# Two gated cross-attention layers on one sequence per core: all stages by 128 tokens in one written order

## The chip, the cores and the metric

One Trainium2 chip, all 8 cores, one sequence of the batch per core; the cores exchange nothing. The metric is the device time of the slowest core in microseconds (us). Engines: PE (TensorE, matmuls and transposes), DVE (VectorE), ACT (ScalarE), POOL (GpSimd), SP (its queue issues loads).

## What is computed

Per core `x` is 256 tokens x 128 features and `ctx` 256 x 128; 16 heads of width 8.

```
x = x + tanh(g_xattn[0]) * causal_softmax_attention(layernorm(x), ctx, ctx)      # no projections
x = x + tanh(g_ffn[0])   * (fp8_quantised(layernorm(x)) @ W8.T + bias)
x = x + tanh(g_xattn[1]) * attention_with_relative_bias(layernorm(x) @ wq, ctx @ wk, ctx @ wv) @ wo
x = x + tanh(g_ffn[1])   * sum over the top 2 of 8 experts of gate_e * silu(x' @ w1[e]) * (x' @ w3[e])   # x' = layernorm(x)
```

Every row of 128 features is normalised and quantised by itself, so all but the attention keys and values (which come from `ctx` alone) can be done for any 128 tokens apart from the other 128.

## The kernel before, in words

The core holds its 256 tokens as two chunks `c` of 128 tokens on the partitions (`NT` = 2). Each engine has a program written by hand; semaphores couple them. Each engine runs its own program strictly in order.

An attention layer goes in two passes. The fp32 queries and keys are split in three bf16 parts, which stand in slots of `qx` and `kx`; PE transposes them (`turn_piece`, L911; copies into `qA` and `kS`), and a **first pass** (`first_pass`, L931) makes scores with queries on the partitions, of which DVE takes the row maximum (`maxima`, L697: 28 reductions of 128x512 from PSUM, 12 in layer 0 and 16 in layer 1). The maxima become a further row of the queries (`turn_maxima`, `qB`), so that the **second pass** (`second_pass`, L972) makes transposed scores less the maximum; ACT takes the exponential (`exponentials`, L359). In layer 0 POOL masks the diagonal blocks (L550); in layer 1 the exponentials are multiplied by exp(bias), a 128x512 product per head: nine heads on POOL (L569), the seven of `DVE_HEADS` on DVE (L826). PE sums the values (`values`, L986), DVE or ACT copy (`o`), PE transposes back, and DVE divides (`heads_out`, L704).

The order around the change is set by two lists sorted by written times, `ORDER0` and `ORDER1` (`order_of_layer0`, L59, and `order_of_layer1`, L95). Between and behind them stand plain code stretches, each over both chunks before the next starts:

- L744 to L807 on DVE, the **path between layers**: `x1`, its statistics, the distance from the mean, the scale, five fp8 steps, `x2`, its statistics, and the new queries in three parts. Most steps are a pair, one instruction for each chunk; scalars per token are one instruction for both.
- L1099 to L1136 on PE: w1, w3, wq and wg are multiplied by the centring matrix, the fp8 product, two transposes, the query projection; blank matmuls (`keep_warm`, L1052) fill gaps.
- behind layer 1: output projection, logits, gates, and the experts in four steps `t`, chunk 0 in t = 0, 1 and chunk 1 in t = 2, 3 (`expert_products`, L1166). Chunk 0 is weighted and summed on POOL (L585, L588, L591), chunk 1 on PE with diagonal matrices (`expert_sum`, L1172; diagonals from ACT, L475).

PSUM banks in layer 1: first pass three (`pS[0]`, `pS[1]`, `pX[1]`), second pass two (`pE`). The bias table `ebias` is spread by four loads of 768 KB from a small DRAM table, written once ACT has made `dist`; all are issued by SP (L337 to L342), behind w1 and w3 (1 MB, L333 and L334).

Of the kernel before, what the change touches and what calls it, by code (L numbers as in the profile page):

```python
# [56 lines left out]

def order_of_layer0():  # L59

    at = {("table turn",): -9.0, ("table",): -8.5, ("distances",): 0.2, ("write",): 0.25, ("k1",): -7.05, ("k1 out",): -5.8, ("q rest",): -4.94}
    for i in range(PIECES):
        at["K", i] = -8.0 + 0.1 * i
        at["Q", i] = (-5.0, -4.9, 0.5, 3.2)[i]
        at["Q out", i] = (-4.95, 0.5, 2.1, 6.2)[i]
        for k in range(2):
            at["K out", i, k] = (-7.0 + k, -4.6 + 0.05 * k, 0.3 + 0.1 * k, 6.5 + 1.0 * k)[i]
    at["q high", 0], at["q high", 1], at["gates",] = -6.5, -4.9, 2.6
    at["k1 high",], at["v0",], at["k1 rest",], at["k1 middle",], at["k1 low",] = 8.2, 7.0, 12.1, 12.3, 12.6
    for n in range(UNITS0):  # L70
        at["first", n] = n
    for p in range(NP):
        at["max", p] = max(last_unit(p) + 3.05, 1.5 * p + 4.05)
        at["stack", p] = at["max", p] - 0.55
        for h in (2 * p, 2 * p + 1):
            at["second", h] = at["max", p] + min(1.05 + 0.5 * p, 2.05) + 0.75 * (h % 2)
            at["mask", h] = at["second", h] + 0.5
    for g in range(NG):
        for kb in range(NT):
            at["values", g, kb] = at["second", HG * g + HG - 1] + LAG[g] + 0.5 * kb  # L80
        at["out", g] = at["values", g, 1] + 0.6
    for g in range(NG):

        at["turn", g] = at["second", H - 1] + 0.3 + 0.01 * g if g < EARLY else at["values", NG - 1, 1] + 0.3 + 0.01 * g
# [1143 lines left out]
```

## Time and profile before

| | us |
|---|---|
| median of 2 runs (77.5 to 77.82) | 77.66 |
| the profiled execution | 77.8 |
| its span on the slowest core, first to last instruction | 76.1 |
| the other cores' spans | 74.9 to 75.8 |
| busy in the span: PE / DVE / ACT / POOL | 63.5 / 63.6 / 47.1 / 36.0 |

The profile covers one execution; busy time is the union of an engine's instructions. Of the 77.8 us, 1.7 lie outside the span. A duration runs from an instruction's start to its end; two independent instructions in a row overlap a little (a maximum lasts 0.69 and the next starts 0.60 later).

### The profile page before, as it was taken

The numbers are of one execution on the slowest core, as the hardware profiler recorded it, in microseconds if no ns is written. First come the engines' busy times: TensorE is split into PE (matmuls) and PEld (weight loads), VectorE is DVE, ScalarE is ACT, GpSimd is POOL, SyncE is SP. The second block draws the span as 40 slices with busy tenths as digits, with TensorE's granted clock in tenths as the row PEclk, the third lists the DMA queues.
The fourth block names the chain that finished last, engine by engine and source line by source line (L and its number), as shares of the span: only waits on it lengthen the run. The fifth ranks groups of instructions, "written<-read, shape, count | busy, mean of one in ns | idle before, by whom it ended". The sixth has DMA issues, their size and how long they took to land.

```text
span 76.1 us, 1548 instructions; the slowest of 8 cores (74.9 to 76.1 us)
## 1 busy us (share of the span) xinstructions
PE 63.5 (83%) x508; PEld 35.4 (47%) x508; DVE 63.6 (84%) x180; ACT 47.1 (62%) x106; POOL 36.0 (47%) x65
## 2 busy tenths in 40 slices
PE   2997979897889989998969897795973779999970
PEld 1332835665544665363945543442240358444560
DVE  5578789999999658997597999999999746899980
ACT  3426797499965999984438389649990011395800
POOL 6864182044656760700300079998982000639900
DMA  0840498318979999900000000000000000000002
GB/s 0 173 137 11 89 271 212 102 15 170 126 167 195 210 217 256 296 27 0 0 0 0 0 9 4 0 0 0 0 0 0 0 0 9 0 0 0 4 0 69
DMA packets 6728, 5.27 MB, mean 69 GB/s; under 512 B 1040, under 2 KB 6672, under 8 KB 6720
## 3 DMA queue, kind: packets, MB, share of 16 engines
q1 hardware_dynamic: 6448, 5.04, 30.0%
q10 hardware_dynamic: 272, 0.13, 0.6%
q8 instruction: 4, 0.07, 0.4%
q14 instruction: 4, 0.03, 0.1%
HBM read 5.01 MB, written 0.16 MB: 68 GB/s over the span
## 4 chain that ended last, share of the span: by engine, by line
PE 37%; DVE 33%; ACT 16%; DMA 4%; issue 4%; POOL 1%; ACTq 0%; DVEq 0%
DVE qx L697 12%; DVE probs L826 12%; ACT kS L352 9%; PE pO L1010 5%; DMA ctxn<-ctx_n 4%; PE pS L1170 4%; ACT probs L365 3%; PE pO L1178 3%; PE pE L979 3%; PE pX L1170 2%; PE pE L1170 2%; PE pE L1109 1%; DVE kx L640 1%; PE pE L917 1%; PE pX L1094 1%
## 5 line engine op out<-in xcount | busy, mean ns | idle before, releaser
L365 ACT ACTIVATE probs<-pE 128x384 f32<-128x384 f32 (+1 forms) x32 | 16.9, 546 | 5.7 <-PE pE L981 2.7
L569 POOL TENSOR_TENSOR probs<-probs,ebias 128x512 f32<-128x512 f32 x9 | 12.6, 1417 | 7.6 <-ACT probs L365 7.5
L697 DVE TENSOR_REDUCE qx<-pS 128x2 bf16<-128x512 f32 (+1 forms) x19 | 12.7, 689 | 0.7 <-PE pS L948 0.6
L550 POOL TENSOR_SCALAR_AFFINE_SELECT probs<-probs 128x256 f32<-128x256 f32 x16 | 6.8, 433 | 8.1 <-ACT probs L365 7.7
L1010 PE MATMUL pO<-probs,vals 128*9 128x256 f32 (+1 forms) x128 | 8.3, 354 | 1.8 <-DVE probs L826 1.6
L979 PE MATMUL pE<-qB,kS 128*128 128x256 bf16 x32 | 8.5, 276 | 1.3 <-ACT probs L365 0.8
L826 DVE TENSOR_TENSOR probs<-probs,ebias 128x512 f32<-128x512 f32 x7 | 9.1, 1340 | 0.0
L1059 PE MATMUL pS<-blank 128*128 128x512 bf16 x12 | 5.3, 632 | 1.4 <-POOL blank L497 1.4
L524 POOL TENSOR_TENSOR rs<-rs,minus_half 128x2 f32<-128x2 f32 x3 | 2.3, 751 | 8.6 <-DVE rs L615 8.6
L697 DVE TENSOR_REDUCE qx<-pX 128x2 bf16<-128x512 f32 x9 | 6.2, 688 | 0.0
L979 PEld LDWEIGHTS pE<-qB,kS 128*128 128x128 bf16 x32 | 3.1, 96 | 5.6 <-ACT probs L365 3.4
L969 PE MATMUL pX<-idb,qx 128*128 128x128 bf16 x32 | 4.4, 220 | 1.0 <-DVE qx L697 0.7
L948 PE MATMUL pS<-kS,qA 128*128 128x256 bf16 x22 | 4.1, 275 | 1.2 <-DVE qx L697 1.1
L352 ACT ACTIVATE kS<-pE 64x512 bf16<-64x512 bf16 x8 | 4.7, 590 | 0.6 <-PE pE L917 0.5
L1010 PEld LDWEIGHTS pO<-probs,vals 128*9 128x9 f32 x128 | 2.4, 89 | 5.0 <-issue 4.1
L981 PE MATMUL pE<-qB,kS 128*128 128x256 bf16 x16 | 4.4, 272 | 0.0
L524 POOL TENSOR_TENSOR rh<-rh,minus_half 128x2 f32<-128x2 f32 x1 | 0.7, 688 | 7.7 <-DVE rh L618 7.7
L469 ACT ACTIVATE th<-pS,rh 128x512 f32<-128x512 f32 x3 | 2.1, 687 | 3.4 <-POOL rh L524 2.4
L969 PEld LDWEIGHTS pX<-idb,qx 128*128 128x128 bf16 x32 | 2.6, 98 | 2.6 <-ACT qB L352 1.8
L1059 PEld LDWEIGHTS pS<-blank 128*128 128x128 bf16 x12 | 1.7, 145 | 4.1 <-issue 2.7
L352 ACT ACTIVATE qB<-pX 128x256 bf16<-128x256 bf16 x8 | 3.0, 379 | 0.9 <-PE pX L969 0.9
L352 ACT ACTIVATE atT<-pO 128x128 f32<-128x128 f32 x1 | 0.3, 277 | 5.3 <-PE pO L1150 5.3
(223 smaller groups left out, 161.1 us busy)
## 6 DMA issues: line engine op xcount, KB each, us to landing
ebias<-bias_by_distance SPq DMA_DIRECT2D x4, 768.0 KB, 12.0
w_s<-w SPq DMA_DIRECT2D x2, 512.0 KB, 7.1
ctxn<-ctx_n ACTq DMA_DIRECT2D x1, 128.0 KB, 3.4
x_s<-x SPq DMA_DIRECT2D x1, 128.0 KB, 2.9
ctxt<-ctx_t SPq DMA_DIRECT2D x1, 128.0 KB, 4.3
out<-y SPq DMA_DIRECT2D x2, 64.0 KB, 1.5
wk_s<-wk SPq DMA_DIRECT2D x1, 64.0 KB, 4.1
wv_s<-wv SPq DMA_DIRECT2D x1, 64.0 KB, 3.8
```

The costliest lines, as they stand in the source:

```text
L352: nc.scalar.activation(dst, src, ACT.Copy).then_inc(sems[sem], 1)
L365: nc.scalar.activation(probs[layer][:, g % PB, j, :], pE[h % 2][:, 0:n], ACT.Exp, scale=1.0 if layer else SCALE).then_inc(sems[f"exp{layer ...
L550: pool.affine_select(out=pu, in_=pu, compare_op=ALU.is_ge, fill=0.0, base=0, pattern=[[0, NT], [1, P]], channel_multiplier=-1).then_inc(se ...
L569: pool.tensor_tensor(pu, pu, bias_of(h), ALU.mult).then_inc(sems["pmp1"], 1)
L697: v.tensor_reduce(dst, pS[n % 3][:, :].rearrange("p (n k) -> p n k", k=width), AX.X, ALU.max, negate=True).then_inc(sems[f"max{layer}"], 1)
L826: v.tensor_tensor(pu, pu, bias_of(h), ALU.mult).then_inc(sems["pmv1"], 1)
L969: last = tr(dst[:, c * P:(c + 1) * P], qx[layer][:, n:n + 2, :, :].rearrange("p h s e -> p (h s e)"), idb[:, :])
L979: mm(dst[:, 0:S], k[:, 0:P], q, start=True, stop=True)
L981: last = mm(dst[:, S:2 * S], k[:, P:S], q, start=True, stop=True)
L1010: last = mm(dst, vals[layer][:, kb, HG * g + j, :], src, start=(kb == 0), stop=(kb == NT - 1), skip_group_check=True)
L1059: mm(pS[i % 2][:, :], blank[:, 0:P], blank[:, :], start=True, stop=True)
L1170: mm(bank[:, :], x3T[:, c * P:(c + 1) * P], w[:, cols], start=True, stop=True).then_inc(sems[sem], 1)
```

## The change

One list, `ORDER`, names 416 items in a written sequence (`kind.layer.chunk.unit`), and each engine runs, in that sequence, the items whose home it is (`HOME`, `SHARED`). All items are per 128 tokens: attention too, where a unit is two heads of one chunk, or four in layer 0 for chunk 0, which sees one block of keys. Kinds used below: `F` first pass, `M` maximum, `T`/`B` maxima turned and copied, `G` second pass, `E` exponential, `W` mask or bias, `V` values, `OC` copy of the output, `OT`/`AT` turned heads and division, `kT`/`kc` and `qT`/`qc` keys and queries turned and copied, `x1s`/`xd`/`fp8` the path between layers, `x3`, `lg`, `rank`, `gk`, `h1`/`th`/`si`, `h3`/`ev`, `dg`/`acc` the logits, gates and experts.

- The path between layers of chunk 0 stands among the attention of chunk 1 in layer 0; that of chunk 1 among the attention of chunk 0 in layer 1; the experts of chunk 0 among the end of the attention of chunk 1.
- PSUM is shared out as `S` 2 banks (first pass), `E` 2 (second pass), `O` 1 (values) and `C` 3 (all else).
- DVE takes 4 of the 16 layer 1 bias units, POOL 12. DVE takes over two key copies; eight copies of `B` go from being all DVE's in layer 0 to 4 DVE and 4 ACT.
- w1, w3 and wg are no longer centred: x3 itself is made centred, with `wogc` = centred wo and the centring matrix in place of the identity. The fp8 weight takes 7 steps in place of 9. `keep_warm` is gone (the 12 blank matmuls at the start stay). Both chunks are summed over experts on PE, so ACT makes 16 diagonals in place of 8.
- x and ctx are loaded in two pieces each. w1 and w3 are issued behind the write of the small bias table.

```diff
-def order_of_layer0():
...
-ORDER0, ORDER1 = order_of_layer0(), order_of_layer1()
+ORDER = [tuple(int(p) if p.isdigit() else p for p in item.split(".")) for item in """
...
+W.0.1.1 T.0.1.2 B.0.1.2 G.0.1.2 E.0.1.2 F.0.1.6 OT.0.0.1 G.0.1.3 M.0.1.7 E.0.1.3 W.0.1.2 M.0.1.6 kT.1.0.1 kc.1.0.1.0
+T.0.1.3 AT.0.0.1 W.0.1.3 B.0.1.3 dec.3 G.0.1.5 E.0.1.5 kc.1.0.1.1 V.0.1.0 x1.0 x1b.0 dec.4 G.0.1.4 v1p V.0.1.1 G.0.1.6
...
+SHARED = dict(
+    kc=lambda layer, kb, hf, k: "act" if layer or kb or k == 0 else "dve",
+    qc=lambda layer, c, hf: "act" if layer and hf else "dve",
+    B=lambda layer, c, g: "dve" if quad(layer, c) else "act",
+    OC=lambda layer, c, hf: "act" if layer else "dve",
+    W=lambda layer, c, u: "dve" if layer and u % 4 == 3 else "pool",
+)
...
+BANKS = dict(S=2, E=2, C=3, O=1)
+FAMILY = dict(F="S", G="E", V="O", acc="O")
...
-            load(x_s[:, :, :], x.rearrange("(c p) d -> p c d", p=P), "ldx")
+            for c in range(NT):
+                load(x_s[:, c, :], x[tokens(c), :], f"ldx{c}")
...
+            sp.wait_ge(*done("dist"))
+            load(dist_d, dist[:, :], "distw")
             load(w1_s[:, :, :], w1.rearrange("e i o -> i e o"), "ldw1")
             load(w3_s[:, :, :], w3.rearrange("e i o -> i e o"), "ldw3")
...
+                elif kind == "W":
+                    layer, c, u = at_
+                    pool.wait_ge(sems["table"], TOTAL["table"])
+                    pool.wait_ge(*done("E", *at_))
+                    pool.tensor_tensor(probs[1, c][:, u], probs[1, c][:, u], bias_of(c, u), ALU.mult).then_inc(sems[counter(*item)], 1)
...
+            def take(item, *emptied):
+
+                for sem, k in freed.get(BANK[item], ()):
+                    pe.wait_ge(sem, k)
+                freed[BANK[item]] = emptied
...
+                elif kind == "x3T":
+                    pe.wait_ge(*done("wogc"))
+                    take(item, done("x3c", c))
+                    mm(bank(*item)[:, 0:P], center[:, :], x2T[:, tokens(c)], start=True, stop=False)
+                    pe.wait_ge(*done("aTc", c))
+                    signal(mm(bank(*item)[:, 0:P], wogc[:, :], atT[:, tokens(c)], start=False, stop=True), *item)
```

What this moves, at three places. Names with a number left out are buffers or layers; `qx<-pS` is a maximum, `x<-at` is x1.

DVE at the end of layer 0's attention, before:

```order
L702 COPY o<-pO 128x256
L711 RECIPROCAL rd<-pX 128x8 x2
L714 TENSOR_TENSOR at<-pX,rd 128x64 x2
L745 TENSOR_SCALAR half<-tg 128x1
L748 SCALAR_TENSOR_TENSOR x<-at,tg,x_s 128x128 x2
L609 BN_STATS bn<-x 128x6 x2
L612 BN_AGGR mv<-bn 128x2 x2
L615 TENSOR_SCALAR rs<-mv 128x2
L756 TENSOR_SCALAR d<-x,mv 128x128 x2
```

and DVE at the same step of chunk 0 now:

```order
L710 TENSOR_TENSOR at<-pC,rd 128x64
L700 TENSOR_REDUCE qx<-pS 128x2 x2
L708 RECIPROCAL rd<-pC 128x8
L710 TENSOR_TENSOR at<-pC,rd 128x64
L657 TENSOR_SCALAR mag<-code 128x128
L811 SCALAR_TENSOR_TENSOR x<-at,tg,x_s 128x128
L659 TENSOR_SCALAR fold<-mag 128x128
L609 BN_STATS bn<-x 128x6
L611 BN_AGGR mv<-bn 128x2
L614 TENSOR_SCALAR rs<-mv 128x1
L670 TENSOR_SCALAR d<-x,mv 128x128
```

The pairs are gone: each step is one instruction of one chunk, and the next one needs it.

DVE in layer 1, among its 16 maxima, before:

```order
L697 TENSOR_REDUCE qx<-pX 128x2
L826 TENSOR_TENSOR probs<-probs,ebias 128x512
L697 TENSOR_REDUCE qx<-pS 128x2 x2
L697 TENSOR_REDUCE qx<-pX 128x2
L697 TENSOR_REDUCE qx<-pS 128x2
L826 TENSOR_TENSOR probs<-probs,ebias 128x512
```

and now, where chunk 1's path meets chunk 0's maxima:

```order
L685 TENSOR_TENSOR yq<-yq,mg 128x128
L687 TENSOR_TENSOR qz<-yq,mg 128x128
L700 TENSOR_REDUCE qx<-pS 128x2
L692 SCALAR_TENSOR_TENSOR xsw<-floor,wsc,rs 128x1
L700 TENSOR_REDUCE qx<-pS 128x2
L821 SCALAR_TENSOR_TENSOR x<-pC,xsw,x1b 128x128
L609 BN_STATS bn<-x 128x6
L611 BN_AGGR mv<-bn 128x2
L614 TENSOR_SCALAR rs<-mv 128x1
L700 TENSOR_REDUCE qx<-pS 128x2 x4
L630 TENSOR_SCALAR qx<-pC,rs 128x16x8
```

The maxima of layer 1 now read only the two `pS` banks, and steps of the path stand among them.

PE at the end, before (from the logits on):

```order
L1163 MATMUL pO<-wgc,x3T 128x8 x2
L1170 MATMUL pS<-w1c,x3T 128x512
L1170 MATMUL pE<-w3c,x3T 128x512
L1170 MATMUL pS<-w1c,x3T 128x512
L1170 MATMUL pE<-w3c,x3T 128x512
L1170 MATMUL pX<-w1c,x3T 128x512
L1170 MATMUL pX<-w3c,x3T 128x512
L1170 MATMUL pS<-w1c,x3T 128x512
L1170 MATMUL pE<-w3c,x3T 128x512
L1178 MATMUL pO<-ev,diag 128x128 x8
```

and now:

```order
L1043 MATMUL pC<-w_s,x3T 128x512
L946 MATMUL pO<-probs,vals 9x128 x16
L955 MATMUL pC<-idf,o 128x128 x4
L1049 MATMUL pC<-w_s,x3T 128x512
L1019 MATMUL pC<-idf,at 128x128
L1030 MATMUL pC<-wog,atT 128x128
L1023 MATMUL pC<-x2T,center 128x128
L1025 MATMUL pC<-atT,wogc 128x128
L1058 MATMUL pO<-ev,diag 128x128 x4
L1035 MATMUL pC<-wg_s,x3T 128x8
L1043 MATMUL pS<-w_s,x3T 128x512 x2
L1049 MATMUL pE<-w_s,x3T 128x512
```

Three of chunk 0's four products stand ahead of the last values, the fourth right behind their transposes, and only four are left for chunk 1.

## Rows read from the trace of the kernel before

**Rows 1.** The page: span, and busy time of each engine.
```profile
span 76.1 us, 1548 instructions; the slowest of 8 cores (74.9 to 76.1 us)
...
PE 63.5 (83%) x508; PEld 35.4 (47%) x508; DVE 63.6 (84%) x180; ACT 47.1 (62%) x106; POOL 36.0 (47%) x65
```
**Rows 2.** Busy time by stretch (start:end, length, then each engine's busy time).
```profile
0.00:11.30 11.30, 9.09 (x53) 4.39 (x53) 8.14 (x27) 6.36 (x13) 7.02 (x24) 1.00 0.47 112
11.30:29.40 18.10, 16.48 (x192) 10.31 (x191) 15.80 (x49) 14.58 (x32) 8.57 (x19) 1.00 0.82 164
29.40:40.70 11.30, 10.19 (x64) 6.02 (x63) 9.05 (x43) 7.66 (x20) 2.27 (x4) 1.00 0.25 75
40.70:59.20 18.50, 14.08 (x134) 6.85 (x132) 18.49 (x24) 12.38 (x28) 12.59 (x9) 1.00 0.01 1
59.20:76.10 16.90, 13.62 (x70) 7.86 (x70) 12.17 (x43) 6.10 (x16) 5.52 (x10) 1.00 0.03 9
```
**Rows 3.** The chain that ended last, from 58.6 on (start, length, what).
```profile
58.61 0.61 DVE probs L826
...
59.35 1.09 PE pO L1010 x16
...
60.95 0.45 PE pX L1022 x2
...
62.73 0.68 PE pS L1154 x4
...
64.43 0.96 PE pS L1170 x2
...
66.25 0.86 PE pS L1170 x2
...
71.56 2.18 PE pO L1178 x16
...
73.77 0.35 DVE y L896
```
**Rows 4.** Groups by line on DVE, shapes apart (count, busy us, mean ns).
```profile
L826 DVE TENSOR_TENSOR probs<-probs,ebias 128x512 f32<-128x512 f32 x7 | 9.1, 1340 | 0.0
...
L685 DVE COPY qB<-pX 128x256 bf16<-128x256 bf16 x8 | 2.3, 285 | 0.1
...
L609 DVE BATCH_NORM_STATS2 bn<-x 128x6 f32<-128x128 f32 x6 | 1.4, 282 | 0.0
L714 DVE TENSOR_TENSOR at<-pX,rd 128x64 f32<-128x64 f32 x8 | 1.4, 220 | 0.0
...
L612 DVE BATCH_NORM_AGGREGATE mv<-bn 128x2 f32<-128x6 f32 x8 | 1.2, 174 | 0.0
```
**Rows 5.** DVE in time order: the first maximum, and a pair of the path.
```profile
11.34 0.69 DVE L697 TENSOR_REDUCE qx<-pS 128x4 bf16<-128x512 f32 x1
...
33.66 0.49 DVE L777 TENSOR_TENSOR qz<-yq,mg 128x128 bf16<-128x128 f32 x2
```
**Rows 6.** Time order in layer 1: maxima on DVE, and PE refilling the bank.
```profile
44.31 1.29 DVE L697 TENSOR_REDUCE qx<-pS 128x2 bf16<-128x512 f32 x2
...
45.06 0.39 PE L948 MATMUL pS<-kS,qA 128*128 128x256 bf16 x2
...
45.51 0.69 DVE L697 TENSOR_REDUCE qx<-pX 128x2 bf16<-128x512 f32 x1
```
**Rows 7.** Single lines: durations ns min/median/max, first and last start.
```profile
L826 DVE TENSOR_TENSOR probs<-probs,ebias x7: 679/1447/1826, 46.1 to 58.5; 128x512 f32<-128x512 f32 x7
...
L569 POOL TENSOR_TENSOR probs<-probs,ebias x9: 1262/1277/1707, 44.3 to 56.0; 128x512 f32<-128x512 f32 x9
...
L780 DVE SCALAR_TENSOR_TENSOR xsw<-xs,w8s_s,rs x1: 218/218/218, 34.1 to 34.1; 128x2 f32<-128x2 f32 x1
```
**Rows 8.** Time order: POOL's bias products, and a small DVE product beside a POOL sum.
```profile
44.29 8.30 POOL L569 TENSOR_TENSOR probs<-probs,ebias 128x512 f32<-128x512 f32 x6 [7.07 <-ACT probs L365]
...
69.34 0.72 POOL L588 TENSOR_TENSOR ev<-ev 128x256 f32<-128x256 f32 x1
69.39 0.69 DVE L880 TENSOR_TENSOR sc<-gr,rsq 128x2 f32<-128x2 f32 x1
```
**Rows 9.** Stretches of 2 us: granted clock and DMA share are the second and third last of a row.
```profile
30.00:32.00 2.00, 1.90 (x5) 0.72 (x5) 1.90 (x10) 1.95 (x6) 1.09 (x2) 1.00 1.03 329
32.00:34.00 2.00, 2.00 (x13) 1.30 (x11) 1.93 (x12) 1.77 (x5) 0.47 (x2) 1.00 0.17 59
...
58.00:60.00 2.00, 0.65 (x12) 0.38 (x16) 2.00 (x8) 0.00 (x0) 0.00 (x0) 1.00 0.00 0
```

More of the change, by code:

```diff
@@ L54, in last_unit @@
-def last_unit(p):
-    return 3 * (p // 2) + 1 + p % 2
-def order_of_layer0():
[L61 to L84, printed above, removed]
-    at["heads", 0], at["heads", 1] = at["out", NG - 1] - 0.01, at["out", NG - 1] + 0.5
-    for i in range(PIECES):
-        at["K1", i] = (17.36, 17.37, 19.1, 19.11)[i]
-        for k in range(2):
-            at["K1 out", i, k] = 18.4 + 0.1 * i + 0.05 * k
-    for i in range(DECODE_STEPS):
-        at["decode", i] = UNITS0 + 0.5 * i
-    return sorted(at, key=at.get)
@@ L890, in _ @@
[L890 to L897 removed]
+                    dve.wait_ge(*done("dec", step - 1))
@@ new lines, in first_pass, with turn_maxima @@
+                signal(last, "F", layer, c, u)
+            def turn_maxima(layer, c, g):
+                take(("T", layer, c, g), done("B", layer, c, g))
+                for u in ((g,) if quad(layer, c) else (2 * g, 2 * g + 1)):
+                    pe.wait_ge(*done("M", layer, c, u))
+                dst = bank_b("T", layer, c, g)
+                for a in range(2):
+                    last = tr(dst[:, a * P:(a + 1) * P], stack_of(qx[layer], c * H + HG * g + 2 * a), idb[:, :])
+                signal(last, "T", layer, c, g)
@@ new lines, in second_pass @@
+            def second_pass(layer, c, u):
+                dst, q, k = bank("G", layer, c, u), qB[layer][:, c], kS[layer]
+                take(("G", layer, c, u), done("E", layer, c, u))
+                pe.wait_ge(*done("B", layer, c, group_of(layer, c, u)))
+                for j, h in enumerate(heads_of(layer, c, u)):
+                    if quad(layer, c):
+                        last = mm(dst[:, j * P:(j + 1) * P], k[:, h, 0:P], q[:, h // 2, :], start=True, stop=True)
+                    else:
+                        for kb in range(NT):
+                            last = mm(dst[:, (2 * j + kb) * P:(2 * j + kb + 1) * P], k[:, h, tokens(kb)], q[:, u, :], start=True, stop=True)
+                signal(last, "G", layer, c, u)
@@ new lines, in turn_heads, with by_token @@
+            def turn_heads(layer, c, hf):
+                pe.wait_ge(*done("OC", layer, c, hf))
+                take(("OT", layer, c, hf), done("AT", layer, c, hf))
+                dst = bank("OT", layer, c, hf)
+                for a in range(2):
+                    last = tr(dst[:, a * P:(a + 1) * P], o[layer][:, c, hf, a * P:(a + 1) * P], idf[:, :])
+                signal(last, "OT", layer, c, hf)
+            def by_token(item, w):
+                for c in range(NT):
+                    last = mm(bank(*item)[:, c * D:(c + 1) * D], ctxt[:, tokens(c)], w[:, :], start=True, stop=True)
+                signal(last, *item)
```

1530 lines of the change are left out of this document (740 added, 790 removed).

## Prediction, written before the changed kernel ran

> **What bounds the kernel now.** I read the page first: DVE and PE are each busy over 80% of the span, ACT 62%, POOL 47% [rows 1]. PE's share says little, since blank matmuls and modelled ends are in it. The busy times by stretch come next, cut where the work changes: up to the first maximum, the attention of layer 0, the path between the layers, the attention of layer 1, the tail [rows 2]. The reader is to see DVE's column. In layer 1's attention it is busy 18.49 of 18.50 us: DVE is the limit there, without a gap. In layer 0 it is busy 15.80 of 18.1, on the path 9.05 of 11.3, in the tail 12.17 of 16.9. So from the first maximum to the last bias product (11.3 to 59.2, 47.9 us) DVE works 43.3 and idles 4.6; the head idles 3.2 and the tail 4.7. The chain that ended last says what holds the tail [rows 3]: PE makes values, transposes, projections, then eight expert products back to back at 0.86 each, then the sum over experts, then y. Both chunks wait for all of it.
>
> The change leaves DVE's kinds of work nearly alone and re-orders them. So I make the sum from three terms: when the first maximum starts, how long DVE takes from there to the last bias product (its work plus its idle time), and the tail behind that. It is made against the profiled execution, span 76.1 and time 77.8 (1.7 outside the span). That run stands 0.14 above the median of 77.66; I leave that out.
>
> **Head.** Before, the first maximum starts at 11.34 [rows 5]. Now DVE does 33 instructions ahead of it, where it did 26: the two key copies taken over, both query copies of chunk 0, and one difference of layer 1's keys are new there. At about 0.42 for a copy and 0.3 for a small product that is some 1.7 more. The loads in halves and some idle time of the 3.2 [rows 2] give back 0.7. First maximum at 12.3, **+1.0**. Bounds: 0 (all hidden in the idle time) to +2.
>
> **DVE's work from there to the last bias product.** It starts from 43.3 and changes by:
> - three bias products fewer (7 to 4) at 1.34 [rows 4]: -4.0
> - four `qB` copies to ACT at 0.285 [rows 4]: -1.1; one more `qA` copy of 0.4; two weight-decoding steps fewer at 0.22: -0.4
> - the division of layer 1's chunk 0 now falls inside: two reciprocals at 0.18 and two products at 0.22 [rows 4]: +0.8
> - x3, its statistics and logits of chunk 0, six instructions of 0.17 to 0.29 [rows 4]: +1.3
> - the path by chunks. A pair such as L777 took 0.49 for two [rows 5], since independent instructions overlap. Now each waits for the one ahead of it: 0.28 and a gap of 0.03. For 14 pairs that is 14 x 0.1 = 1.4. Six scalar steps that served both chunks now run twice at 0.17: 1.0. Together +2.4
> - key splitting of layer 1, the larger part of it now here: +0.3
>
> That makes 43.0: no less work than before. The change must live on idle time.
>
> **Locks with POOL.** A bias product on DVE takes 0.68 at its fastest and 1.83 at its slowest [rows 7]; the fastest is the last one, when POOL had finished. POOL's own is 1.26 alone and six of them took 8.30, or 1.38 each [rows 8]. A DVE product of two columns took 0.69 beside a POOL sum of 0.72 and both ended together [rows 8]; its like took 0.22 with POOL idle [rows 7]. Maxima read PSUM and hold 0.69 beside the same POOL products. So a DVE instruction with SBUF operands waits for POOL's running one. The Trainium skill (GPSIMD Engine Reference, Specifications) says that GpSimd shares its SBUF interfaces with VectorE, in contention with instructions that have two SBUF inputs or use a 2-port mode. By that rule the change is worse than a count of durations says, and the trace agrees by the 0.69 against 0.22. Before, nearly all that DVE did beside POOL's bias products was maxima. Now some eight small SBUF instructions of chunk 1's path and chunk 0's x3 stand there. I take 0.25 for each, **+2.0**; the bounds are 0 and 8 x 0.47 (0.69 less 0.22) = 3.8.
>
> **DVE's idle time.** Of 4.6, 2.25 stood on the path, where both chunks waited for POOL's power and for PE and ACT round trips. There the other chunk's maxima and copies now stand, so it goes. The 2.3 of layer 0's attention has no reason to go. What is new are gaps from the first pass having two banks, priced as a rival below. I take 2.5; bounds 0.5 and 5.
>
> First maximum 12.3 + 43.0 + 2.0 + 2.5 puts the last bias product's end at 59.8 (before 59.2).
>
> **Is another engine late?** POOL has 12 bias products in place of 9. The first can start when the first maxima of layer 1 have gone round, which by DVE's instructions is about 41. 12 x 1.38 + 0.7 for a power is 17.3, so it ends near 58.5, some 1.3 ahead of DVE. ACT gains eight diagonals at 0.31, four `B` copies and two `o` copies and loses four 128x512 weight copies: near 49 busy, no limit. PE loses the centring of w1 and w3 and the blank matmuls. The bias table had its last bytes at about 32 [rows 9]; 1 MB of w1 and w3 is now ahead of it, which at the 200 to 300 GB/s of these rows adds 3 to 5, so at most 37, ahead of 41.
>
> **Tail.** Before, 16.9 from the last bias product to the end. Now the last values belong to chunk 1 alone. From there to the first expert product took 5.1 (59.35 to 64.43) [rows 3]; with half the values matmuls (0.55 in place of 1.09) and one chunk in place of two at each transposition I take 4.2, and 0.15 ahead of it. Chunk 0's first sum over experts stands in between; eight such matmuls took 2.18 with a wait inside [rows 3], so I take 0.9 for four, and 0.6 of it in view, as a copy on ACT runs beside it. Then four products at 0.86 [rows 3] and chunk 0's second sum: 4.3. Behind the last product: `ev` 0.7, sum 0.9, y and gaps 0.5: 2.1. From y's end (74.12) to the span's end 2.0 as before. Together 13.35, say 13.4, **-3.5**. Bounds 11.5 (the powers and sums hidden) and 15 (each round trip of chunk 1 exposed in full).
>
> Span 59.8 + 13.4 = 73.2, time 73.2 + 1.7 = **74.9 us**, 3.6% under 77.66. A measurement of this kernel can tell about 2% from no change, that is 76.1 and 79.2.
>
> **Rivals.**
> - *DVE at its floor.* Idle time 0.5 in place of 2.5 and locks 0.5 in place of 2.0: span 73.2 - 2.0 - 1.5 = 69.7, time 71.4. For it: in layer 1 before there was no gap at all [rows 2]. Against: the path is now a chain on DVE itself, and its powers go through POOL's queue.
> - *POOL becomes layer 1's limit.* At the slowest row of 1.71 [rows 7] twelve products take 20.5, with the power 21.2 from 41: end 62.2, span 75.6, time 77.3, within 2%. For it: POOL was busy without gap for 8.30 us, and the spare 1.3 is small. Against: 1.71 is the maximum of nine, 1.28 the median.
> - *Two banks starve DVE, and the kernel is slower.* A maximum ends at 45.00 (44.31 + 0.69), PE refills that bank from 45.06 to 45.45 [rows 6]; the next maximum of the same bank could start 0.5 after the release. With two banks DVE has one other maximum, 0.60, to bridge it: a margin of 0.1. PE runs in order, and a second pass unit (0.33), values (0.55) or a transposition standing ahead of the refill breaks it. If every one of the 27 later maxima waits x, the time is 74.9 - 2.5 + 27x: no change at x = 0.2, 2% slower from 0.25 on; at 0.3 it is 80.5. For it: the three-bank kernel has no such wait in layer 1, and C's three banks carry everything else in order. Against: in the new order maxima stand at most four in a row, with other DVE work between.
> - *PE's clock.* The granted clock is 1.00 in each of these stretches, the 2.4 GHz level, even in 58 to 60 where PE is busy 0.65 of 2.0 [rows 9]. Without the blank matmuls PE has longer gaps. At the 1.2 GHz level the last four products would cost 3.4 more: 78.3. The Trainium skill (TensorE: Matmul & The Clock Gate, Part 1) says that the throttled state is the default and that activity releases it, which speaks for this rival; the row of 58 to 60 speaks against.
>
> **How the numbers follow.** Forecast 0.45, floor 0.20, POOL 0.17, two banks 0.13, clock 0.05. The forecast's own range, 73 to 76.9, lies for some four fifths under 76.1. Faster by over 2%: 0.45 x 0.8 + 0.20, about 0.57. Within 2%: the rest of the forecast, POOL, and parts of clock and of two banks, 0.27. Slower: most of two banks and the rest of clock, 0.16. The range of 8 in 10 goes from 71.2, the floor, to 79.2, which holds POOL, the clock and the bank waits up to x = 0.25.
>
> **What would show it.** Right, step by step: first maximum near 12.3; DVE busy near 43 between it and the last bias product, which ends near 59.8; small DVE instructions with SBUF operands in layer 1 lengthened to 0.4 and more while POOL multiplies; the exit from there 13 to 14 us. Wrong: DVE idle over 5 us between first maximum and last bias with PE's first pass named as its releaser (two banks); POOL's products without a gap and PE's values waiting for them while DVE is done (POOL); a granted clock below 1 (clock); or a bias table landing after the first layer 1 exponentials, which would be a step that I have ruled out.

## The result and the profile of the changed kernel

The changed kernel takes 76.95 us (median of 11 runs, 75.78 to 80.55) beside 77.52 (77.5 to 77.83) for the kernel before on the same chip. The ratio is **0.982, 95% interval 0.977 to 0.987**: 1.8% faster, with an interval that reaches from 1.3% to 2.3%; it is half of the 3.6% that I forecast, and inside my range. In some executions the cores of a die run longer at a lower clock, or one core alone does, and the ratio leaves those out: it counts four of the 11 runs (75.78 to 76.87) and not the profiled one (77.5). The medians over all runs, 76.95 and 77.52, are only 0.7% apart.

The page, to be laid beside [rows 1]:

```profile
span 75.0 us, 1949 instructions; the slowest of 8 cores (72.9 to 75.0 us)
...
PE 62.1 (83%) x628; PEld 40.2 (54%) x628; DVE 60.6 (81%) x187; ACT 47.6 (63%) x113; POOL 37.1 (49%) x69
...
PEclk9999999999999995555555899999999999999999
```

DVE works 3.0 us less than before and PE's count of instructions rises from 508 to 628. The rise comes from smaller units (the values' matmuls alone go from 128 to 224) and from chunk 0's sums over experts, now on PE. What [rows 2] had nowhere is the row of 5s: from about 28 to 41 us the granted clock is at the 1.2 GHz level. The busy times by stretch, cut at the first maximum and at the end of DVE's last bias product:

```profile
0.00:11.39 11.39, 8.38 (x50) 3.98 (x51) 8.62 (x33) 7.41 (x18) 8.40 (x26) 1.00 0.29 72
11.39:30.00 18.61, 15.91 (x214) 11.45 (x213) 17.95 (x56) 12.68 (x29) 8.15 (x19) 0.95 0.97 211
30.00:41.00 11.00, 8.81 (x62) 5.61 (x61) 8.93 (x33) 5.14 (x12) 1.69 (x4) 0.50 0.12 33
41.00:58.83 17.83, 16.18 (x220) 11.17 (x218) 14.92 (x32) 13.66 (x32) 15.45 (x14) 0.98 0.01 2
58.83:75.00 16.17, 12.85 (x91) 8.00 (x89) 10.20 (x37) 8.76 (x25) 3.45 (x10) 1.00 0.03 9
```

Read DVE's column. From the first maximum to the last bias product (47.44 us) it works 17.95 + 8.93 + 14.92 = 41.8 and idles 5.6. In layer 1's attention it is no longer busy without a gap: 14.92 of 17.83. The tail is 16.2 where it was 16.9. DVE's four longest waits over the whole span (line, releaser, us in all, times, longest):

```profile
DVE x L830 <- PE pC L1030: 2.0, 2, 1.7
DVE kx L587 <- DMA ctxn<-ctx_n: 1.3, 1, 1.3
DVE y L839 <- PE pO L1058: 1.2, 2, 1.0
DVE qx L700 <- PE pS L904: 1.0, 3, 0.6
```

The maxima (L700) waited for the first pass only 1.0 us in 3 places: two banks do not starve DVE. The longest wait is that of chunk 0's x3 (L830) for its projection, 1.7 us.

This is core 1, the slowest. The other die's cores in the same execution have spans of 72.9 to 73.6. Core 4 (span 73.3) between the same two points:

```profile
11.03:57.16 46.13, 38.89 (x490) 27.14 (x490) 41.68 (x119) 31.57 (x72) 25.34 (x35) 0.93 0.41 94
```

DVE's work is the same (41.7), its idle time 4.5, and the 1.7 us at x3 stand there too, as on all eight cores. The tail is 16.1 to 16.2 on all eight. What makes core 1 longer by 1.7 us lies ahead of the tail: 0.4 in the first maximum, 1.2 in DVE's idle time. In the kernel before, seven of the eight cores also have shorter spans than the profiled one, mostly since their first maximum starts near 10.46 (10.25 to 11.35); now it starts at 10.76 to 11.39.

In time order, what stands between DVE's last bias product and chunk 1's first expert products (it answers to [rows 3]):

```profile
58.14 0.69 DVE L804 TENSOR_TENSOR probs<-probs,ebias 128x512 f32<-128x512 f32 x1
...
58.55 1.41 POOL L548 TENSOR_TENSOR probs<-probs,ebias 128x512 f32<-128x512 f32 x1
...
59.10 1.02 PE L1043 MATMUL pC<-w_s,x3T 128*128 128x512 f32 x2
...
60.05 1.06 PE L946 MATMUL pO<-probs,vals 128*9 128x128 f32 x32
...
62.16 1.10 PE L1049 MATMUL pC<-w_s,x3T 128*128 128x512 f32 x2
...
63.10 0.27 PE L1019 MATMUL pC<-idf,at 128*128 128x128 f32 x1
...
64.72 1.06 PE L1058 MATMUL pO<-ev,diag 128*128 128x128 f32 x8
...
65.76 1.96 PE L1043 MATMUL pS<-w_s,x3T 128*128 128x512 f32 x4
...
72.70 0.35 DVE L839 SCALAR_TENSOR_TENSOR y<-pO,sc,x 128x128 f32<-128x128 f32 x1 [0.96 <-PE pO L1058]
```

Chunk 1's last values (60.05) start when POOL's last bias product has ended (59.96), 1.1 behind DVE's; but PE shows no idle time ahead of them, as an expert product of chunk 0 (59.10) runs on it until then. Which of the two sets the start is answered by run 9. Then an expert product of chunk 0 (62.16) and its first sum (64.72) stand on PE ahead of chunk 1's own first expert product at 65.76.

### The profile page after: what moved, and what is told of

It is laid out like the page before. It is cut to its first block, busy times and chain, and to the rows that moved or that the text cites. A ratio compares the mean times of both kernels' runs of the same rounds, so it can differ in the third digit from the quotient of the medians.

```text
span 75.0 us, 1949 instructions; the slowest of 8 cores (72.9 to 75.0 us)
## 1 busy us (share of the span) xinstructions
PE 62.1 (83%) x628; PEld 40.2 (54%) x628; DVE 60.6 (81%) x187; ACT 47.6 (63%) x113; POOL 37.1 (49%) x69
## 4 chain that ended last, share of the span: by engine, by line
PE 39%; DVE 38%; issue 7%; DMA 5%; POOL 3%; ACT 3%; ACTq 1%; DVEq 0%; POOLq 0%
DVE qx L700 10%; PE pO L946 8%; DMA ctxn<-ctx_n 5%; PE pO L1058 4%; PE pS L904 4%; PE pE L927 4%; PE pS L1043 2%; PE pC L955 2%; DVE qA L792 2%; POOL probs L548 2%; DVE probs L804 2%; DVE bn L609 2%; PE pC L914 2%; ACT kS L335 2%; PE pS L902 1%
## 5 line engine op out<-in xcount | busy, mean ns | idle before, releaser
L445 ACT ACTIVATE probs<-pE 128x512 f32<-128x512 f32 x28 | 16.5, 597 | 5.3 <-PE pE L924 2.6
L700 DVE TENSOR_REDUCE qx<-pS 128x2 bf16<-128x512 f32 (+1 forms) x28 | 18.8, 691 | 1.1 <-PE pS L904 1.0
L946 PE MATMUL pO<-probs,vals 128*9 128x128 f32 x224 | 9.6, 293 | 1.3 <-DVE probs L804 0.6
L540 POOL TENSOR_SCALAR_AFFINE_SELECT probs<-probs 128x256 f32<-128x256 f32 (+1 forms) x12 | 5.9, 495 | 9.0 <-ACT probs L445 9.0
L927 PE MATMUL pE<-qB,kS 128*128 128x128 bf16 x96 | 9.4, 227 | 0.2
L335 ACT ACTIVATE kS<-pC 64x512 bf16<-64x512 bf16 x12 | 7.0, 588 | 1.2 <-PE pC L868 0.9
L946 PEld LDWEIGHTS pO<-probs,vals 128*9 128x9 f32 x224 | 5.2, 93 | 4.3 <-issue 3.4
L335 ACT ACTIVATE qB<-pC 128x256 bf16<-128x256 bf16 x12 | 4.6, 379 | 1.8 <-PE pC L914 1.8
L335 ACT ACTIVATE diag<-idf,gk 128x128 f32<-128x128 f32 x16 | 5.0, 391 | 0.4 <-DVE gk L733 0.4
L914 PE MATMUL pC<-idb,qx 128*128 128x128 bf16 x32 | 4.5, 223 | 0.6 <-DVE qx L700 0.4
L804 DVE TENSOR_TENSOR probs<-probs,ebias 128x512 f32<-128x512 f32 x4 | 3.9, 979 | 0.0
L877 PE MATMUL pC<-idb,qx 128*128 128x128 bf16 x24 | 2.8, 249 | 0.8 <-DVE qx L640 0.8
```

The source lines that it names most:

```text
L335: nc.scalar.activation(dst, src, ACT.Copy, scale=scale).then_inc(sems[counter(kind, *at_)], 1)
L445: nc.scalar.activation(unit_probs(*at_), bank("G", *at_)[:, :], ACT.Exp, scale=1.0 if at_[0] else SCALE).then_inc(sems[counter(*item)], 1)
L540: pool.affine_select(out=pu, in_=pu, compare_op=ALU.is_ge, fill=0.0, base=0, pattern=[[0, HG if c == 0 else 2], [1, P]], channel_multiplie ...
L700: signal(v.tensor_reduce(dst, bank("F", layer, c, u)[:, :].rearrange("p (n k) -> p n k", n=len(hs)), AX.X, ALU.max, negate=True), "M", lay ...
L804: signal(v.tensor_tensor(probs[1, c][:, u], probs[1, c][:, u], bias_of(c, u), ALU.mult), *item)
L914: last = tr(dst[:, a * P:(a + 1) * P], stack_of(qx[layer], c * H + HG * g + 2 * a), idb[:, :])
```

## The experiments

Each ratio is to the kernel before, with its 95% interval. `behind(anchor, items)` and `put(anchor, items)` take the items out of ORDER and put them behind the anchor.

**1. Blank matmuls on the path of the changed kernel.**

```diff
+                    for _ in range(BLANKS[c]):    # BLANKS = (12, 6), ahead of each qzT; 4 ahead of each ff
+                        mm(bank(*item)[:, 0:S], blank[:, 0:P], blank[:, 0:S], start=True, stop=True)
```

PE's wait for the C bank is moved ahead of the blanks, as they write into that bank.

> The changed kernel with blank matmuls written into the C bank just taken: 12 ahead of chunk 0's quantised transposition, 6 ahead of chunk 1's, 4 ahead of each feed-forward product. Nothing else differs. Theory (PE's clock): the granted clock of 0.50 from 28 to 41 us comes from PE standing nearly idle on chunk 0's path, and it lengthens every PE step that DVE waits for there, so with the blanks the clock stays at 1.00, DVE's idle time between first maximum and last bias product falls from 5.6 to 3.5 to 4.5 us and the ratio to the kernel before falls from 0.982 to 0.96 to 0.97 (1 to 1.6 us). Rival (the clock costs nothing, since DVE bounds the stretch): the clock goes up but DVE's idle time stays within 0.5 of 5.6 and the ratio stays at 0.975 to 0.99; the blanks may even cost 0.3 us. Second rival (the blanks do not reach it): the clock still falls to 0.50 near 28 us.

Measured: 0.992 [0.991, 0.994], slower than the change without them. Yet the cores' spans in the profiled execution are 72.9 to 74.7 at clocks of 0.977 and 1.00. In the executions that the ratio counts the time is 2.4 to 2.9 above the slowest span, where it is 1.8 to 1.9 in the changed kernel (2.5 in its profiled execution). So no theory of the three holds as written: the clock came up, and the time did not follow it. The part of the first theory on DVE's idle time does hold on the four cores whose clock stayed at 1.00: they idle 4.1 to 4.5 us between the first maximum and the last bias product. One of them (core 1, span 72.9):

```profile
11.03:56.66 45.63, 39.63 (x517) 28.15 (x516) 41.54 (x119) 31.49 (x72) 25.24 (x35) 1.00 0.43 95
```

So of the 5.6 us on the changed kernel's slowest core at most about 1.5 is the clock; the rest stays at full clock. On the profiled core, at 0.977, DVE still waited 1.7 us at x3 and 1.0 at the maxima. Its long span (74.7) also comes from a first maximum at 11.76, where the cores at 1.00 have 11.03 to 11.46.

**2. The kernel before without its blanks.** The four `keep_warm` calls on the path (6, 2, 2 and 16 matmuls) are removed.

> The kernel before without its 26 blank matmuls of the path between the layers (6, 2, 2 and 16); those of the start stay. Theory (PE's clock): without them the granted clock, 1.00 throughout before, falls to 0.50 for some us behind the path (29 to 41 us), the first maxima of layer 1 start 0.5 to 1.5 us later and the ratio is 1.01 to 1.02. Rival (PE's own work holds the clock, as the row of 58 to 60 us with 0.65 busy of 2.0 at 1.00 made me believe): clock 1.00 throughout, ratio 0.995 to 1.005; then the lower clock of the changed kernel has another cause than the blanks.

Measured: **1.009 [1.008, 1.011]**. Stretches of 2 us of this kernel, PE first in a row, the granted clock third from its end:

```profile
34.00:36.00 2.00, 1.33 (x6) 0.66 (x6) 1.52 (x8) 0.99 (x5) 0.00 (x0) 1.00 0.00 0
36.00:38.00 2.00, 0.95 (x4) 0.66 (x4) 1.11 (x6) 0.99 (x5) 0.70 (x1) 0.62 0.00 0
38.00:40.00 2.00, 1.00 (x10) 0.92 (x11) 1.86 (x8) 0.39 (x2) 0.00 (x0) 0.50 0.00 0
40.00:42.00 2.00, 2.00 (x16) 1.60 (x14) 1.18 (x3) 1.30 (x3) 0.00 (x0) 0.50 0.00 0
```

The theory holds at the low end of its price: the blanks held the clock of the kernel before, and they are worth 0.7 us there. The row of 58 to 60 [rows 9], one short idle place at 1.00, had made me believe that PE's own work would hold it.

**3. Chunk 0's experts wholly behind chunk 1's attention.**

```diff
+behind('AT.1.1.1', 'aT.0 aTc.0 x3T.0 ... h3.0.1 ev.0.1')   # 27 items
```

> The changed kernel with one part of the change undone: all of chunk 0's items from its output projection's transposition to its expert values (27 items) stand behind chunk 1's last projection product instead of among its attention. Theory (the change pays in the tail, since chunk 0's experts run beside chunk 1's attention): DVE's last bias product ends 1 to 2 us earlier, but the stretch from there to the end grows from 16 to about 20 us, ratio 1.01 to 1.04. Rival (the tail is a chain of chunk 1 alone, and chunk 0's items only stand in its way): the tail grows by less than the attention shrinks, ratio 0.96 to 0.985.

Measured: 1.076 [1.072, 1.081], far above both. The end has two chains one behind the other: 24.3 us on the slowest core, from 58.4 to 82.7, where 20 were expected, and DVE's last bias product ends between 56.2 and 58.6, hardly earlier than in the changed kernel (56.7 to 58.8).

**4. Both chunks' experts together behind the attention**, in turn, as the kernel before has them.

```diff
+put('AT.1.1.1', 'aT.0 aT.1 aTc.0 aTc.1 ... ev.0.1 ev.1.1 acc.0.0 dg.0.1 ... y.0 acc.1.0 acc.1.1 y.1')
```

> The changed kernel with both chunks' output projections, gates and experts together behind the attention, item by item in turn, as in the kernel before; all else as changed. It is the fair undoing of this part: the run in which chunk 0's items stood wholly ahead of chunk 1's had two chains one behind the other (1.076). Theory (chunk 0's experts among chunk 1's attention are worth the 3.5 us that I forecast, less what they cost there): DVE's last bias product ends 2 to 3 us earlier than 58.8, the tail is 17 to 18 long, the ratio is 0.99 to 1.01. Rival (the experts' early place is worth nothing, since their work in the attention costs what the tail gains): ratio 0.978 to 0.988.

Measured: **1.105 [1.102, 1.108]**. DVE's last bias product ends 1.6 us earlier (57.3), as its work suggests, but the end is 26.6 us long. Two of its stretches, and then rows of PE in time order:

```profile
56.00:60.00 4.00, 2.53 (x34) 1.28 (x34) 1.06 (x1) 0.99 (x3) 2.39 (x2) 0.60 0.02 4
...
64.00:68.00 4.00, 3.81 (x11) 2.41 (x10) 2.54 (x15) 0.81 (x3) 2.78 (x10) 0.50 0.01 2
```

```profile
67.35 1.92 PE L1055 MATMUL pS<-w_s,x3T 128*128 128x512 f32 x2
...
69.06 1.72 PE L1061 MATMUL pC<-w_s,x3T 128*128 128x512 f32 x2
...
72.34 1.02 PE L1055 MATMUL pS<-w_s,x3T 128*128 128x512 f32 x2
```

On this core PE idled at the end of the attention, the clock fell to 0.50 and stayed there for the projections and the first four expert products: 1.7 us each (67.35 to 69.06) in place of 0.86. But core 0 of the same execution (span 79.7) kept 1.00 from 56 to 74, makes its products at 0.86 each, and its end is still 23.4 long (56.3 to 79.7). Its PE in time order, and its ACT:

```profile
68.46 1.02 PE L1061 MATMUL pE<-w_s,x3T 128*128 128x512 f32 x2
...
72.04 1.16 PE L1070 MATMUL pO<-ev,diag 128*128 128x128 f32 x8 [1.16 <-ACT diag L347]
73.75 3.52 PE L1070 MATMUL pO<-ev,diag 128*128 128x128 f32 x16 [0.55 <-DVE y L851]
```

```profile
68.39 4.77 ACT L347 ACTIVATE diag<-idf,gk 128x128 f32<-128x128 f32 x16
```

The sums over experts wait for ACT's sixteen diagonals, and those of chunk 1 for the one O bank that chunk 0's y empties. So the half clock accounts for some 3 of the 10 us by which the slowest core's end grew. The early place of chunk 0's experts is worth far more than the 3.5 us of my forecast in this kernel, but most of that is not a gain over the kernel before, which has both chunks' products in turn too, a tail of 16.9 at full clock, and chunk 0's sums on POOL: it is what the new kernel's order, its sums on PE and its shared banks would lose.

**5. Both chunks' paths together behind layer 0's attention**, in turn, as before.

```diff
+put('AT.0.1.1', 'kc.1.1.0.0 x1.0 x1.1 x1s.0 x1s.1 ... qlow.1.0 qlow.1.1')
```

> The changed kernel with the other half undone: both chunks' paths between the layers item by item in turn behind layer 0's attention, as in the kernel before; layer 1 and the tail as changed. Theory (the path among the other chunk's attention removes 2.25 us of DVE's idle time): DVE idles 2 us more between 30 and 41 us, the ratio rises from 0.982 to 1.00 to 1.015. Rival (the path in one piece costs nothing, since pairs of small DVE instructions overlap, which I had priced at 2.4 us against the change): ratio 0.975 to 0.99.

Measured: **1.086 [1.083, 1.090]**, beyond the theory's 1.00 to 1.015 and against the rival. The direction of the theory holds, its size doesn't. Core 3 (span 80.4) from its first maximum to its last bias product, and a stretch in which PE does nothing and the clock falls:

```profile
11.03:64.19 53.16, 39.27 (x491) 27.31 (x490) 41.82 (x119) 31.23 (x72) 25.02 (x35) 0.90 0.35 81
```

```profile
30.00:32.00 2.00, 0.00 (x0) 0.00 (x0) 1.76 (x11) 0.45 (x1) 1.23 (x3) 1.00 0.54 173
...
34.00:36.00 2.00, 0.40 (x2) 0.21 (x2) 1.83 (x9) 0.28 (x1) 0.00 (x0) 0.50 0.00 0
```

DVE's work is that of the changed kernel (41.8); it idles 11.3 us where the cores of the changed kernel idled 4.5 to 5.7. With 3 and 4 it says that neither half of the change stands alone: each undone by itself costs 10 to 13% against the changed kernel (1.086, 1.076 and 1.105 over 0.982), both together (the kernel before) 1.8%.

**6. Three banks for the first pass, two for the rest.**

```diff
-BANKS = dict(S=2, E=2, C=3, O=1)
+BANKS = dict(S=3, E=2, C=2, O=1)
```

> The changed kernel with three PSUM banks for the first pass and two for the transpositions and projections (it has two and three). Theory (two banks cost little): DVE's waits for the first pass, 1.0 us in 3 places, fall to 0.3 or less, but the transpositions wait for each other, and the ratio is 0.98 to 1.01. Rival (my rival of two banks, in its weak form): the first pass was what held DVE, and the ratio falls to 0.965 to 0.975.

Measured: 1.056 [1.051, 1.060], outside both. Waits of this kernel:

```profile
DVE qx L700 <- PE pS L904: 3.2, 6, 1.0
...
DVE qA L792 <- PE pC L877: 1.8, 1, 1.8
```

And PE's group of the transpositions of the slots (idle time before them at the end of the row):

```profile
L914 PE MATMUL pC<-idb,qx 128*128 128x128 bf16 x32 | 4.9, 241 | 3.0 <-DVE rq L633 1.4 <-ACT wqc L335 0.7 <-DVE at L710 0.5
```

DVE waits more for the first pass although that has a bank more. PE's transpositions (L914) stand 3.0 us where they stood 0.6 in the changed kernel, for DVE and ACT to empty a C bank of something else (`rq`, `wqc`, `at`), and PE takes its work in order, the first pass behind them. The scarce bank is C, not S.

**7. All 16 bias products of layer 1 on DVE.**

```diff
-    W=lambda layer, c, u: "dve" if layer and u % 4 == 3 else "pool",
+    W=lambda layer, c, u: "dve" if layer else "pool",
```

> The changed kernel with all 16 bias products of layer 1 on DVE, so that POOL is idle beside DVE's work there. It measures the locks by themselves. Theory (POOL's products lengthen DVE's products and its small instructions with SBUF operands): each of the 16 takes 0.65 to 0.70 where the 4 took 0.98 on average, and DVE's small SBUF instructions of 41 to 59 us shorten, but 12 x 0.69 = 8.3 us more work stand on DVE, so the ratio is 1.04 to 1.07. Rival (no locks, the 0.98 is the operation's own time beside other causes): 0.9 to 1.0 each, DVE 11 to 12 us more, ratio 1.10 or above.

Measured: 1.082 [1.077, 1.087], above the theory's 1.04 to 1.07 and below the rival's 1.10. The product, first in the changed kernel and then here (ns min/median/max):

```profile
L804 DVE TENSOR_TENSOR probs<-probs,ebias x4: 692/931/1361, 45.7 to 58.1; 128x512 f32<-128x512 f32 x4
```

```profile
L804 DVE TENSOR_TENSOR probs<-probs,ebias x16: 679/682/693, 40.4 to 67.1; 128x512 f32<-128x512 f32 x16
```

All 16 take 0.68 with POOL idle: the locks between DVE's and POOL's bias products are real. The other half of the theory fell. Small instructions on SBUF are not shortened here, since they were not lengthened in the changed kernel either:

```profile
43.97 0.29 DVE L637 CAST qx<-rq 128x256 bf16<-128x256 f32 x1
44.30 0.29 DVE L640 TENSOR_TENSOR qx<-rq,qx 128x128 bf16<-128x128 f32 x1
...
44.77 1.27 POOL L548 TENSOR_TENSOR probs<-probs,ebias 128x512 f32<-128x512 f32 x1 [0.68 <-ACT probs L445]
```

POOL's product before this one ended at 44.09: the two small ones stand in its gap of 0.68. Beside POOL's masks in layer 0 others did lengthen, which tells that it is the overlap that counts:

```profile
17.39 0.64 POOL L540 TENSOR_SCALAR_AFFINE_SELECT probs<-probs 128x512 f32<-128x512 f32 x1 [0.45 <-ACT probs L445]
17.60 0.56 DVE L604 TENSOR_TENSOR kx<-rk,kx 128x128 bf16<-128x128 f32 x1
...
29.80 0.28 DVE L604 TENSOR_TENSOR kx<-rk,kx 128x128 bf16<-128x128 f32 x1
```

**8 to 10. Three edits of the end**, alone and together: chunk 1's second values product behind chunk 0's projection; one bias product more on DVE; its last values and their copy ahead of chunk 0's gates on ACT (in 10 only).

```diff
+behind('x3p.0', 'V.1.1.1 OC.1.1.0')                 # 8 and 10
+    W=lambda layer, c, u: "dve" if layer and u % 4 == 3 or (layer, c, u) == (1, 1, 6) else "pool",   # 9 and 10
+behind('V.1.1.2', 'V.1.1.3 OC.1.1.1')               # 10
```

> The changed kernel with two items moved back a little: chunk 1's second values product and its copy stand behind chunk 0's output projection instead of ahead of it. Theory (order of PE): DVE waited 1.0 us at chunk 0's x3 for the projection, which stood behind a values product that waited for DVE itself; with the move that wait falls under 0.3 and the ratio falls from 0.982 by 0.004 to 0.012 (0.3 to 0.9 us). Rival (the tail is set by chunk 1's values behind the last bias product, which POOL ends 1.1 us behind DVE): ratio within 0.003 of 0.982.

> The changed kernel with one bias product more on DVE: that of the last but one pair of chunk 1 in layer 1, which POOL did last (58.55 to 59.96). Theory (POOL ends late, and chunk 1's values wait for it): the product moves into a DVE gap that stood there for ScalarE's tanh, the last values matmuls start 0.5 to 0.8 us earlier and the ratio falls from 0.982 by 0.004 to 0.010. Rival (the tail is PE's own, 4 expert products and 3 sums over experts that stand nearly without gap from 65.6 us): ratio 0.979 to 0.986. On the locks: the product on DVE takes 0.97 or less beside POOL's power, against 0.69 for one alone.

> The changed kernel with three changes of the end: chunk 1's second values product behind chunk 0's projection, its last values product and copy ahead of chunk 0's gate exponentials on ScalarE, and one more bias product on DVE. Theory (the tail's added time is waits of chunk 1's chain for chunk 0's items in ScalarE's and POOL's order): the stretch from DVE's last bias product to the end falls by 1.0 to 1.5 us and the ratio is 0.965 to 0.975. Rival (PE's own work bounds the tail): the first expert product of chunk 1 starts earlier but the end moves by less than 0.4 us, ratio 0.977 to 0.985.

Measured: 0.988 [0.985, 0.992], 0.982 [0.979, 0.985], 0.988 [0.986, 0.991]. The rival of 9 holds; 8 and 10 come out worse than theory and rival alike, by a few thousandths. The second half of 9's claim holds: its two products on DVE, 1.29 together, are below 0.97 each. In 9 DVE's last two bias products end at 59.95 and POOL has none left, and yet the values (L946) start at 60.57 on that core, behind chunk 0's product (L1043) at 59.62. They stand 0.95 behind chunk 0's product, as in the changed kernel (59.10 and 60.05). So it is chunk 0's product on PE, and not POOL's last bias product, that sets their start. In 8 the wait at x3 fell from 1.7 to 0.4 us as expected, and nothing came of it. In 10:

```profile
59.31 1.06 PE L958 MATMUL pO<-probs,vals 128*9 128x128 f32 x32
60.30 0.44 PE L967 MATMUL pC<-idf,o 128*128 128x128 f32 x2
...
61.37 0.41 PE L967 MATMUL pC<-idf,o 128*128 128x128 f32 x2 [0.63 <-DVE ev L764]
...
62.90 0.27 PE L1031 MATMUL pC<-idf,at 128*128 128x128 f32 x1
```

The values start 0.74 earlier (59.31 for 60.05), and so does the product of chunk 0 ahead of them (58.36 for 59.10). The second transposition then waits for a C bank that chunk 0's expert product holds until DVE has taken it (`ev`). Chunk 1's projection chain starts at 62.90 for 63.10, and from the first maximum to y the two kernels differ by 0.1 us. From 65.6 on PE is busy nearly without gap.

**11. Half as many blanks, twice as wide** (6, 3, 2 and 2 of 512 columns), and **12. the same with the three edits of the end**.

> As the run with blanks on the path, with half as many blank matmuls of twice the columns (6, 3, 2 and 2 of 512 columns). In that run the cores' spans were 72.9 to 74.7 but the time was 2.4 to 2.9 us above the slowest span, where the changed kernel has 1.7 to 1.9. Theory (the extra comes with the number of PE's instructions, the clock is worth having): the clock stays near 1.00, the slowest span is 73.8 to 74.3, the time outside falls to about 1.9 and the ratio is 0.975 to 0.982. Rival (blanks delay PE's own work by as much as the clock gives back): spans as in the changed kernel or longer, ratio 0.985 to 0.995.

> The three edits of the end together with the 13 wide blank matmuls on the path. Theory (the edits of the end shorten every core, and the longer low clock of one or two cores hid it): the slowest span falls to 73.0 to 73.8 and, with 1.9 to 2.5 outside, the ratio is 0.970 to 0.980. Rival (the end is bound by PE's own work, and the blanks' 2.5 us outside the span stay): slowest span 73.8 to 74.5, ratio 0.983 to 0.990.

Measured: 0.987 [0.984, 0.991] and 0.983 [0.980, 0.986]. In 11 the slowest span is 73.6 to 74.3, as its theory had, and the time 2.5 to 2.7 above it, so the ratio is its rival's; in 12, with the same blanks, the slowest span is 74.0 to 74.7, as the rival had, and the time 1.8 to 2.2 above. So the extra does not come with the number of PE's instructions, nor with the blanks: the run with both paths together has no blanks and 2.5 to 2.8. What it is lies outside the first to the last instruction, where the traces show nothing, and it stays open. No version beats the changed kernel clear of noise.

**The clock, core by core.** The executions that the ratios of the changed kernel and of 8, 9 and 10 count (16, with 128 cores), whose arrangement is alike up to layer 1, sorted by the mean granted clock of a core:

| mean clock | cores | mean span |
|---|---|---|
| 1.00 | 5 | 73.1 |
| 0.977 | 11 | 73.3 |
| 0.954 | 85 | 73.65 |
| 0.932 | 23 | 74.4 |
| 0.909 | 4 | 74.55 |

Four of the five cores at 1.00 are of runs 8 and 10; the changed kernel's own one took 73.5. The kernel before: 264 core spans with a mean of 75.4, at 0.98 to 1.00. That a low clock makes the span long, not the reverse, is seen inside one execution of run 8. Core 3 (span 75.0) first, then core 1 (73.3):

```profile
26.00:28.00 2.00, 0.57 (x5) 0.27 (x5) 1.83 (x7) 0.74 (x3) 1.13 (x3) 1.00 0.96 205
28.00:30.00 2.00, 1.52 (x19) 0.93 (x20) 1.90 (x10) 0.69 (x2) 0.50 (x1) 0.61 1.09 240
30.00:32.00 2.00, 2.00 (x21) 1.09 (x19) 1.01 (x4) 0.28 (x1) 0.55 (x1) 0.53 0.91 307
```

```profile
26.00:28.00 2.00, 1.57 (x28) 0.89 (x26) 1.86 (x7) 1.98 (x6) 0.80 (x3) 1.00 1.08 212
28.00:30.00 2.00, 1.66 (x36) 1.11 (x36) 1.90 (x10) 0.83 (x3) 0.94 (x4) 1.00 0.99 249
30.00:32.00 2.00, 1.30 (x16) 0.77 (x8) 1.86 (x9) 0.91 (x2) 0.49 (x1) 1.00 0.83 187
```

Both start their first maximum within 0.1 us (11.50 and 11.43), and at 29.9 DVE of the two cores is still within 0.15 us. On core 3 PE had 5 matmuls from 26 to 28 and waited for the quantised x; then the clock fell, PE took all of 30 to 32 for 21 matmuls, and DVE, waiting for it, worked 1.01 instead of 1.86. The next maximum starts at 35.98 on core 3 and 34.48 on core 1, and y 1.70 us later (72.68 and 70.98). Core 1 happened to have 28 matmuls in 26 to 28; its clock fell too, but at 36. The kernel's time is the slowest of eight cores, so one core that falls early lengthens it.

## Why the prediction was right in sign and half right in size

Point by point, for the profiled core (span 75.0, forecast 73.2), with the other cores where they differ:

- *Head*: forecast 12.3, measured 11.39. Between the slowest cores nothing was added, the lower bound of the term. But the head I started from, 11.34, was that of a late core: by the medians of eight cores the first maximum moved from 10.46 to 11.16, so 0.7 of the 1.0 came.
- *DVE's work to the last bias product*: forecast 43.0, measured 41.8. The bias products were the mis-sized part: I left those that remain at 1.34 [rows 4]; the four took 0.98 on average, 1.4 us less in all.
- *Locks*: forecast 2.0 for eight small instructions in layer 1. The pair at 43.97 and 44.30 took 0.29 each, and the other small SBUF casts and products there keep their length too; the six that lengthened, about 1.0 us in all, stand in layer 0 beside the masks, and are in the 41.8. The mechanism is right (run 7), the place was wrong: by the order alone I could not tell which small instruction would meet a POOL product, and I took all of them.
- *Idle time*: forecast 2.5, measured 5.6. This is one of the two steps that failed. I let the path's 2.25 go and kept layer 0's 2.3; what came is 0.7 in layer 0, 2.1 in 30 to 41, where DVE waits for a PE at half clock, and 2.9 in layer 1's attention, 1.7 of it at chunk 0's x3. The cores that the clock hurt less idle 4.5 to 4.9, those of run 1 at full clock 4.1 to 4.5. So most of the miss is not the clock.
- *Tail*: forecast 13.4, measured 16.2 on the profiled core and 16.1 to 16.2 on all eight, at full clock. Nearly all of the 3.5 us gain is gone, and this is the larger of the two. Chunk 1's first expert product starts 6.9 us behind DVE's last bias product where the terms gave 4.95: 1.07 of it is ahead of chunk 1's last values, where PE is on chunk 0's product at 59.10 (POOL's last bias product, 1.41 long, ended at 59.96 behind a power for chunk 0's x3, where I had it at 58.5; run 9 shows that taking it away moves nothing), and 0.94 is chunk 0's product at 62.16. I had counted neither of chunk 0's two products on that chain, only its sum. The rest, 0.8, lies in three later parts of about 0.3 each: the four products with a sum between, `ev` to y, y to the end. In run 10 the C banks hold the chain besides.
- *Rivals*: DVE at its floor is out (idle 5.6). POOL as the limit is out: it ended behind DVE only at the last product, and taking that product off POOL gives 0.982 as before. Two banks starving DVE: 1.0 us in all, x = 0.04 where 0.25 was the turning point; run 6 turns it round. The bias table was no limit, as POOL's first product of layer 1 starts at 41.60 when ACT releases it. **The clock**, which I gave 0.05, did fall, though not where I priced it (the last four products) but on the path, and it is a part of the miss and not the whole. I had weighed it by one row, 58 to 60 [rows 9]; the change removes 26 matmuls from the path whose only use is that clock, and the question was how idle PE would be in each place without them, not what one idle place did elsewhere. The Trainium skill (TensorE: Matmul & The Clock Gate, Part 1) speaks of the throttled state as the default that activity lifts; the fall to 0.61 and 0.53 behind a stretch with 5 matmuls in 2 us, on core 3 in the trace above, agrees.

So the forecast's span is near that of the better cores by luck. For the profiled core head, work and locks were 4.1 too high together, idle time and tail 5.9 too low. For core 4, whose span of 73.3 is nearly the 73.2 of my forecast, they were 4.6 too high and 4.7 too low. The gain also sits elsewhere than I had it. I expected 0.4 us between first maximum and last bias product and 3.5 in the tail. The first of these fell from 47.8 to some 46.1 on the cores that the clock hurt less, the tail only from 16.9 to 16.1, and the head took 0.7 back. The gain in the middle is DVE's work (43.3 to 41.7): its bias products fell from 9.1 [rows 4] to 3.9 us, which outweighs the work added. Whether the kernel before would gain as much from that move alone, without any new order, no run here tests.

The clock comes on top. By the table a core at 0.954 pays about 0.55 against the few at 1.00, and the slowest of eight is 0.8 to 1.9 above them, part of it from a late first maximum and not the clock. As an estimate from these spans, the change is worth 2.3 us on a core at full clock (75.4 to 73.1), of which 1.4 are left in the time of the kernel. That the clock alone takes the difference is not shown: with it nearly restored (run 11) the slowest span was still 73.6 to 74.3.

The two halves of the change can't be priced apart: undone alone each costs 10 to 13%, where the whole gives 1.8. What of that is the clock falling further and what is the order and the banks was not separated for the path; for the experts the core that kept its clock shows that some 3 of 10 us are the clock and the rest the order, the diagonals and the banks.

## What to carry to other kernels

Before removing matmuls that only keep TensorE's clock up, list the places where PE will stand with little to do, and price what follows each of them at half clock, on the slowest core and not the mean one. When work of one chunk is moved beside another's, count it on every engine's written order: here two products of chunk 0 on PE, which the forecast had left out, put chunk 1's first expert product 2 us later. In a kernel written as one sequence, a bank shared by many kinds of work is a queue of its own: follow who holds it before moving an item, since an earlier start behind a bank held by another chunk gains nothing. When undoing half of a rearrangement costs several times what the whole gives, the order is fitted to both, and the halves' prices must not be added.
